# A one-core transformer layer chain: attention a's opening reordered, its gated keys turned a step later, and two phase ends taken out

### What does this kernel compute?

```python
# attention a, x normalised, H = 16 heads in groups of 4, KV = 4, D = 128
q = hidden @ Wq; k = hidden @ Wk; v = hidden @ Wv; g = k
qs, ks = softmax(q, -1), softmax(k, -1)
gl = log_sigmoid(g) / 16
sq, sk = rotary(q), rotary(k)
S = S * exp(gl_t) + ks_t v_t^T          # state, step by step over tokens
o_gla = qs_t @ S
y = softmax(causal(sq @ sk^T * D**-0.5)) @ v
x = x + (0.5 * y + 0.5 * o_gla) @ Wo
# then
x = x + ffn(layernorm(x))               # ternary weights, sigmoid(x1) * x2
x = x + attn_b(layernorm(x))            # mxfp4 codes * scales, 16 heads, plain softmax
x = x + ffn(layernorm(x))
```

### Which lines change?

Six things are moved; all that is computed stays.

1. The gated keys of the next batch (`turn_keys(j, 1)`) were turned at the end of the step with `s % 4 == 2`, right behind the rotated keys. Now they are turned at the begin of the step with `s % 4 == 3`, behind the turn of the queries, on TensorE, ScalarE and VectorE alike. The list `turned` follows, so the bank of each turn and what it waits for follow too.
2. On VectorE `row_sums(s, (2, 3))` moves from the begin of a step to the end of the one in front, ahead of `gated_queries`.
3. In the opening the gate of span 0 is computed and split a step earlier on ScalarE and VectorE, the gated queries of step 0 move behind the turn of the queries, and the statistics of tiles 8 to 11 are measured at s = -4.
4. The input of batch 2 is fetched right behind that of batch 1, and batch 3 behind the second query tile.
5. In attention b the statistics of four tiles leave step 1: two stay at the end of it, two go to step 3, with what follows them.
6. The two FFN phases and attention b no longer end with `over()`; their semaphores are cleared once, at the end of the program, before one barrier. Attention a keeps its own.

```diff
@@ the end of ffn_phase and of attention_b_phase
-        ph.over()
+        return ph
@@ attention_a_phase
+        def gated(s):
+
+            return [(s + 1) // TPB] if (s + 1) % TPB == 0 and has(s + 1) else []
...
             turned += [("q", s + 1)] if has(s + 1) else []
+            turned += [("k", j, 1) for j in gated(s)]
             turned += [("p", s, h) for h in range(GRP) if fills(s, h)] if has(s) else []
...
-            turned += [("k", k, 0), ("k", k, 1)] if r == 3 else []
+            turned += [("k", k, 0)] if r == 3 else []
@@ sync
                 fetch_batch(1)
+                fetch_batch(2)
...
-                    if u in (("q", 0), ("q", 1)):
-                        fetch_batch(2 + u[1])
+                    if u == ("q", 1):
+                        fetch_batch(3)
@@ tensor
-                def turn_keys(k):
-                    pe.wait_ge(s_krot.sem, s_krot.at(k))
-                    for n, src in enumerate((krot, ke)):
-                        bank = t_bank("k", k, n)
-                        if n == 1:
-                            pe.wait_ge(s_kg.sem, s_kg.at(k, TPB - 1))
-                        pe.wait_ge(*t_free("k", k, n))
-                        for c in range(TPB):
-                            ins = pe.transpose(bank[:, c * P:(c + 1) * P], src[:, c, :], g.ident[:, :])
-                        ins.then_inc(s_tk.sem)
+                def turn_keys(k, n):
+                    src, bank = (krot, ke)[n], t_bank("k", k, n)
+                    if n == 0:
+                        pe.wait_ge(s_krot.sem, s_krot.at(k))
+                    else:
+                        pe.wait_ge(s_kg.sem, s_kg.at(k, TPB - 1))
+                    pe.wait_ge(*t_free("k", k, n))
+                    for c in range(TPB):
+                        ins = pe.transpose(bank[:, c * P:(c + 1) * P], src[:, c, :], g.ident[:, :])
+                    ins.then_inc(s_tk.sem)
...
                     if has(s + 1):
                         turn_queries(s + 1)
+                    for j in gated(s):
+                        turn_keys(j, 1)
                     if has(s):
                         turn_past(s, 0)
...
                     if r == 3:
-                        turn_keys(k)
+                        turn_keys(k, 0)
@@ scalar
                 def high_keys(k):
+                    ac.wait_ge(s_kg.sem, s_kg.at(k, TPB - 1))
+                    ac.wait_ge(s_u.sem, s_u.at(k * TPB - 2))
...
                     if has(s - 1):
                         weigh_values(s - 1)
+                    for j in gated(s):
+                        turn_gated_keys(j)
...
-                    if r == 2:
+                    if r == 2 and k > 0:
                         log_gate(k)
...
-                    if s in (0, 4):
-                        norm.deviations(ac, 2 + s // 4)
+                    if s in (-2, 4):
+                        norm.deviations(ac, 2 if s < 0 else 3)
...
-                    if r == 2:
+                    if r == 2 and k > 0:
                         split_gates(k)
...
                     if r == 3:
                         turn_keys(k)
-                        turn_gated_keys(k)
...
+                    if r == 1 and k == 0:
+                        log_gate(k)
+                        split_gates(k)
@@ vector
-                    if has(s):
-                        row_sums(s, (2, 3))
-                    if 0 <= tile < TILES and tile % TPB == 0:
-                        norm.inverse(ve, tile // TPB)
-                        norm.normalise(ve, tile, x_tile(g, tile))
                     if has(s + 1):
                         turn_queries(s + 1)
                     if has(s - 1):
                         weigh_values(s - 1)
+                    for j in gated(s):
+                        turn_gated_keys(j)
+                    if 0 <= tile < TILES and tile % TPB == 0:
+                        norm.inverse(ve, tile // TPB)
+                        norm.normalise(ve, tile, x_tile(g, tile))
+                    if s == -1:
+                        gated_queries(0)
...
                     if r == 2:
-                        gate_of(k)
+                        if k > 0:
+                            gate_of(k)
                         max_k(k)
...
                     if r == 1:
                         values(k, 1)
+                        if k == 0:
+                            gate_of(k)
+                    if s == -4:
+                        measure(range(2 * TPB, 3 * TPB))
...
                     if r == 3:
                         turn_keys(k)
-                    if r == 3:
-                        turn_gated_keys(k)
                     if has(s + 1):
                         linear(s + 1)
-                    if has(s + 2) and r != 2:
+                        row_sums(s + 1, (2, 3))
+                    if has(s + 2) and r != 2 and s > -2:
                         gated_queries(s + 2)
...
-                    if -3 <= s < 4:
-                        measure({-3: (8,), -2: (9, 10), -1: (11,)}.get(s, (12 + s,)))
+                    if 0 <= s < TPB:
+                        measure((3 * TPB + s,))
@@ attention_b_phase, scalar
-                    if s == 1:
-                        norm.deviations(ac, 2)
...
+                    if s == 3:
+                        norm.deviations(ac, 2)
@@ attention_b_phase, vector
-                    if s == 1:
-                        for i in range(2 * TPB, 3 * TPB):
-                            norm.statistics(ve, i, x_tile(g, i + TPB))
...
-                    if s == 1:
-                        norm.inverse(ve, 2)
...
+                    if s in (1, 3):
+                        for i in (2 * TPB + s - 1, 2 * TPB + s):
+                            norm.statistics(ve, i, x_tile(g, i + TPB))
...
+                    if s == 3:
+                        norm.inverse(ve, 2)
@@ build_program
-                ffn_phase(nc, g, "ffn1", wt, w_dram, None, pair)
-            attention_b_phase(nc, g, a, pair, w_dram)
+                parts = [ffn_phase(nc, g, "ffn1", wt, w_dram, None, pair)]
+            parts.append(attention_b_phase(nc, g, a, pair, w_dram))
...
-            ffn_phase(nc, g, "ffn2", wt, w_dram, out)
+            parts.append(ffn_phase(nc, g, "ffn2", wt, w_dram, out))
+
+        nc.clear_and_free_semaphores([x for part in parts for x in part.sems])
+        nc.all_engine_barrier()
```

### What does the profiler show before the change?

One profiled execution on the slowest core, in us unless ns is written; L12 is line 12 of the kernel. 1 busy time (PEld: TensorE's weight loads), 2 busy tenths in 40 slices (PEclk: granted clock), 3 DMA queues, 4 the chain that ended last, 5 costly groups with the idle time before them and its releaser, 6 DMA issues. The chain is left out here.

```text
span 2832.9 us, 44944 instructions
## 1 busy us (share of the span) xinstructions
PE 2730.7 (96%) x15401; PEld 2335.6 (82%) x15401; DVE 1878.3 (66%) x3749; ACT 1376.2 (49%) x3345; POOL 796.1 (28%) x725
## 2 busy tenths in 40 slices
PE   6899999999999998999899999999999999999999
PEld 5788888888888887888788888888888888887887
DVE  6777777777777775445666666676766666675443
ACT  4666666666666663334344444444444444443332
POOL 3455666666666661100112010010101010000000
PEclk8999999999999999999999999999999999999999
DMA  5334232322333204100013010111111020002000
GB/s 187 111 105 132 82 134 83 118 91 83 104 99 107 90 23 140 35 1 0 1 34 81 7 38 24 23 38 23 38 23 38 14 47 1 1 12 112 16 15 30
DMA packets 94016, 165.99 MB, mean 59 GB/s; under 512 B 10160, under 2 KB 50656, under 8 KB 93792
## 3 DMA queue, kind: packets, MB, share of 16 engines
q1 hardware_dynamic: 93792, 163.12, 18.9%
HBM read 141.85 MB, written 21.23 MB: 58 GB/s over the span
## 5 line engine op out<-in xcount | busy, mean ns | idle before, releaser
L1583 POOL TENSOR_TENSOR ab_w_lo<-ab_w_raw,ab_w_hi 128x1024 fp32r<-128x1024 f32 x16 | 40.4, 2522 | 917.9 <-ACT ab_w_hi L1578 917.9
L1867 ACT ACTIVATE ab_prob<-psum,ab_ng 128x512 f32<-128x512 f32 x256 | 176.5, 689 | 227.6 <-DVE ab_ng L1960 224.4
L326 DVE TENSOR_TENSOR ffn_hid<-ffn_gate,psum 128x512 f32<-128x512 f32 x88 | 60.5, 687 | 205.6 <-PE psum L85 202.3
L1089 ACT ACTIVATE aa_prob<-psum,aa_mx 128x128 f32<-128x128 f32 (+3 forms) x256 | 132.5, 524 | 124.0 <-DVE aa_mx L1299 123.8
L1974 DVE TENSOR_TENSOR ab_pt_lo<-psum,ab_pt_hi 128x512 fp32r<-128x512 f32 x256 | 164.0, 682 | 34.9 <-ACT ab_pt_hi L1873 34.8
L699 POOL TENSOR_SCALAR aa_prob<-aa_prob,aa_ri 128x128 f32<-128x128 f32 (+3 forms) x256 | 142.7, 569 | 157.4 <-DVE aa_ri L1305 157.4
L85 PE MATMUL psum<-g_xt_hi,aa_xs 128*128 128x512 f32 x512 | 178.7, 409 | 5.3 <-DMA aa_xs<-xt_dram 2.9
L1957 DVE TENSOR_REDUCE ab_mx<-psum 128x1 f32<-128x512 f32 x256 | 175.5, 686 | 0.3 <-DVE ab_ng L1960 0.3
L1873 ACT ACTIVATE ab_pt_hi<-psum 128x512 fp32r<-128x512 f32 x256 | 138.9, 597 | 61.8 <-PE psum L1747 61.7
L85 PE MATMUL psum<-ab_xt_hi,ab_w_hi 128*128 128x512 f32 x384 | 152.0, 396 | 3.2 <-DVE ab_xt_lo L165 3.2
L85 PE MATMUL psum<-ab_xt_lo,ab_w_hi 128*128 128x512 f32 x384 | 151.7, 395 | 0.0
(11 more groups left out here) (315 smaller groups left out, 9267.4 us busy)
## 6 DMA issues: line engine op xcount, KB each, us to landing
aa_xs<-xt_dram SPq DMA_DIRECT2D x112, 512.0 KB, 4.3
aa_z_raw<-in_w SPq DMA_DIRECT2D x66, 256.0 KB, 4.0
w_dram<-g_w SPq DMA_DIRECT2D x33, 256.0 KB, 3.1
xt_dram<-aa_xs SPq DMA_DIRECT2D x16, 512.0 KB, 4.0
wt_a<-w_dram SPq DMA_DIRECT2D x6, 768.0 KB, 12.9
wt_b<-w_dram SPq DMA_DIRECT2D x6, 768.0 KB, 12.1
aa_stage<-in_Wo SPq DMA_DIRECT2D x16, 256.0 KB, 2.8
ab_w_raw<-in_wq_codes SPq DMA_DIRECT2D x8, 512.0 KB, 3.6
```

Of the source, the lines that this page charges most:

```text
L326: ve.tensor_tensor(hid[:, i % 2, :], gate[:, i % 2, :], x_bank(i, 1), ALU.mult).then_inc(s_hid.sem)
L1089: ac.activation(prob[:, h, 0:wide(n)], b_sc[:, h % 2, 0:wide(n)], ACT.Exp, bias=mx[:, h:h + 1], accum_out=rs[:, h:h + 1]).then_inc(s_exp.sem)
L1867: ac.activation(prob[:, t % 2, :], b_sc[t % 2][:, :], ACT.Exp, bias=ng[:, t:t + 1], scale=SCALE, accum_out=rs[:, t:t + 1]).then_inc(s_exp.sem)
```

### What were the times without the change?

| what | value |
|---|---|
| median of 3 runs | 2835.72 us (2834.38 to 2836.2) |
| profiled execution, its time | 2835.06 us |
| profiled execution, span | 2832.9 us |
| PE busy (TensorE matmul) | 2730.7 us, 96% |
| DVE busy (VectorE) | 1878.3 us, 66% |
| ACT busy (ScalarE) | 1376.2 us, 49% |
| POOL busy (GpSimd) | 796.1 us, 28% |
| mean granted TensorE clock | 0.991 |

### What was predicted before the run?

TensorE was taken to bound the kernel, busy about 97% of a batch's steps. Boundaries +37 us, opening -8, phase ends -4 and attention b -3 gave +22 us: 2858 us; 2857 us was predicted, range 2838 to 2871 us.

### Faster or slower?

New time over old: 1.0222, so slower.

The changed kernel takes 2899.93 us (median of 4 runs, 2899.42 to 2901.5) against 2835.96 us before: a ratio of 1.0222, with a 95% interval from 1.0208 to 1.0237. It is 64 us slower. The direction was forecast and the size was not: 2857 us was predicted, and the range ended at 2871 us.

A forecast was written before the change was run, and what follows sets the result against it.

The forecast's parts named there:

- The path of the prediction: At a batch's last chunk, the first past turn takes the queries' bank and waits for their low part ahead of the projection.
- the term of +37 us for the 15 boundaries: Start of a batch's last chunk: about 2.5 us more TensorE standstill at each of 15 boundaries, +37 us.
- a stall of 3.5 us: TensorE, ready at about 445.3 us, stands 3.5 us until VectorE ends the queries' low part near 448.8 us.
- 1.0 us of waits that go: Waits before the change at this boundary, about 1.0 us with that for the gated keys, were to go.
- The opening: First scores' 6.6 us wait for the queries' low part, and some 2 us from the earlier gate: together -8 us.
- The phase ends: Two of three phase ends, of 7.8 us in all, were to go: -4 us.
- Attention b: Attention b's one wait of 3.7 us behind four statistics was to give -3 us.
- The way named as the strongest to the other side: Earlier row sums, emptier VectorE: low part in time, boundaries cost nothing more, 2820 us; chance 0.13 of over 0.2% faster.

### Why the direction was right and the size was wrong

**The main cause.** The change turns the gated keys between the queries and the first past probabilities of a batch's last chunk. All turns share two banks in a fixed order, so the first past turn now falls on the queries' bank. It must wait for VectorE's low part of the queries, and it stands in TensorE's program ahead of a projection of about 3 us that waits for nothing. At 13 of the 15 boundaries of this kind TensorE stood 3.7 to 4.6 us there, at the other two 2.9 and 5.0 us, 59 us in all; the longest such wait before was 1.3 us. Behind such a stall the projection ran in part at half clock, and the 15 projections took some 23 us more than before. The changed kernel took 64 us more than the kernel before. With the gated keys' turn alone put back it took 3 us more (2841.8 against 2838.8 us on that chip), so 61 of the 64 us hang on it. With the turn alone moved on the kernel before it took 2883.1 us, 44 us more than before. With only the past turn put behind the projection, banks unchanged, the loss fell to 17 us (2855.4 us). With VectorE's gated queries put behind the low part it fell to 25 us (2863.8 us).

**The path of the prediction held.** It said that the first past turn takes the queries' bank and waits ahead of the projection, and that VectorE comes late because it does the gated queries first. All of that is in the timelines, at all 15 boundaries.

**The step that failed: the term of +37 us for the 15 boundaries.** It was made of a stall of 3.5 us less 1.0 us of waits that go, 2.5 us each. The 59 steps that hold these boundaries (steps 3 to 61) took 69 us more: TensorE was idle 51 us longer, and busy 19 us longer with the same matmuls. The term was too small by 14 us of idle time and by 19 us of slower work.

*The slower work was left out: the stall was priced at its length.* At one boundary the granted clock was 0.53 over the 3.5 us right behind the stall, where the kernel before has 1.00 throughout, and the projection took 4.11 us from its first matmul's start to its last one's, in place of 2.65. Over the 15 boundaries it took 3.7 to 4.8 us, some 23 us more in all. The steps with the stall have 65 us at half clock by the clock records, where they had none. The Trainium skill, on the page "TensorE: Matmul & The Clock Gate", section "HAM oscillation — how this bites in real kernels", describes the same pattern: waits in a loop drop the clock each time, and the work behind them pays half of the time spent at the low clock. The trace agrees with the pattern, and its price is lower, 23 us where half of 65 us is 32: some of the time at half clock lies in the stall itself (at one boundary from 261.7 us, with TensorE idle until 265.0).

*The stall came near its forecast by luck.* The prediction had TensorE ready 0.4 us behind the start of the queries' turn and the low part ended 3.9 us behind it. Measured were 1.8 and 5.4 us. It left out the gated keys' turn on TensorE itself (0.63 us, and 0.33 to 0.56 us of wait ahead of it). It let VectorE come 0.6 us earlier by the gated keys' low part, but the same turn also left TensorE's program ahead of this point. And it took the earlier row sums for harmless, or for a help. Of the 1.0 us of waits that went, 0.35 us had been for probabilities that GpSimd scales, and not for the gated keys. With the turn moved alone the stall was 2.90 us and the 59 steps had 33 us more idle time, a little under the forecast. The row sums brought it to 3.79 us and 51 us.

**What the row sums cost.** With them alone put back the changed kernel's loss was 38.5 us in place of 64.0 (2877.3 us). They make VectorE wait 0.29 us for an exponential at this point, take 0.1 us themselves, and set off the gated queries later against GpSimd's split of the gated keys, so that these take 2.64 us in place of 2.15. So the turn costs 44 us by itself and 61 us beside the earlier row sums.

**The gains were over-sized.** The opening was to give 8 us. The first scores came 1.0 us earlier than before, TensorE then stood 2.7 us for the gated queries, which VectorE now does last, and step 3 began only 0.1 us earlier. The queries' low part does come ahead of the gated queries there, as forecast. But the same change puts four statistics of VectorE ahead of a normed tile that TensorE turns before the gates, and TensorE stood 6.2 us until that tile was done. With these statistics at their old place, and the gated keys' turn put back, the first scores came at 46.7 us against 52.1 us before, a gain of 5.4 us; with the turn alone put back they came at 50.3 us. The kernel with both put back took 2837.5 us, the same as before within its interval (0.9994 to 1.0013), as its later steps lost what the opening gained.

The phase ends were to give 4 us and gave 1.4: TensorE still stands 1.6 and 2.2 us at the two changes of phase, where it stood 2.4 and 2.8, so most of that time is not the clearing and the barrier that were taken out.

Attention b was to give 3 us and gave none that can be told. Of the 4.5 us that came off between the two FFNs' first matmuls only 1.0 us is idle time of TensorE, less than the 1.4 us of the phase ends: the wait of 3.7 us for the keys is gone, and four waits for the output's low part, 4.3 us together, stand in the list of the changed kernel. The other 3.5 us are shorter busy time, as 6.8 us at half clock in this stretch have become none.

**The sum, put right.** The step boundaries cost 69 us in place of 37, and everything else gave 3 us in place of 15, in the profiles of the two kernels (2899.7 against 2832.9 us). The way named as the strongest to the other side, that an emptier VectorE brings the low part in time, occurred at none of the 15 boundaries.

### What carries over to other kernels?

Where several products take turns on a few banks in a fixed order, an insertion moves every product behind it to another bank; list for each what it now waits for, and what stands behind it in the program that could run meanwhile. Price a stall of TensorE with the slower work behind it: here the work behind 59 us of stalls took some 23 us more. An operation moved ahead on an engine is free only if what it waits for is done at its new place, and if what it pushes back does not fall beside work that slows it.

### What did the runs show of the hardware?

The clock's fall is not all or nothing with the length of the wait. One profile of each kernel, by its clock records, in attention a beyond 100 us:

| kernel | TensorE's stall at most boundaries | stretches at half clock | us at half clock |
|---|---|---|---|
| before | 0.68 us, behind the projection | 3 | 10 |
| gated keys' turn and opening's statistics put back | 0.78 us, behind the projection | 2 | 7 |
| gated keys' turn put back | 0.78 us, behind the projection | 4 | 17 |
| past turn behind the projection | 1.01 + 0.68 us | 5 | 24 |
| VectorE's gated queries later | 1.95 us | 7 | 31 |
| gated keys' turn moved alone | 2.90 us | 12 | 48 |
| row sums put back | 2.90 us | 13 | 55 |
| the full change | 3.79 us | 15 | 65 |

The counts change from one execution of a kernel to the next: the profiled one with the gated keys' turn moved alone took 2876.5 us at a mean clock of 0.986, the other three 2883 to 2885 us at 0.981 to 0.983.

The same four operations of VectorE, a product of two SBUF operands of 128x128 each, took 1.14 us or 2.64 us. The slow ones lay beside GpSimd's split of the gated keys (the changed kernel):

```profile
470.02 1.26 POOL L720 TENSOR_TENSOR aa_kg_lo<-aa_ke,aa_kg_hi 128x512 fp32r<-128x512 f32 x1 [5.45 <-ACT aa_kg_hi L1084]
471.26 2.03 POOL L728 TENSOR_SCALAR aa_z_tern<-aa_z_raw,aa_z_small 128x512 bf16<-128x512 f32 x1
```

The fast ones lay beside the ternary compare (the kernel with the gated queries later, GpSimd and then VectorE):

```profile
458.01 1.99 POOL L728 TENSOR_SCALAR aa_z_tern<-aa_z_raw,aa_z_small 128x512 bf16<-128x512 f32 x1
```

```profile
459.20 1.14 DVE L1298 SCALAR_TENSOR_TENSOR aa_qe<-aa_qe,aa_qinv,aa_grow 128x128 f32<-128x128 f32 x4
```

Of the four slow products the first took 0.35 us. The second began within 0.01 us of the split, took 1.42 us and ended 0.15 us behind it. The third began 0.09 us behind the start of the compare and took 0.77 us, and the fourth, in the middle of the compare, took 0.34 us. With the gated keys' turn moved alone the split met only the fourth product (1.35 us), and the four took 2.15 us. The Trainium skill, on the page "SBUF — State Buffer", section "SBUF: two separate sides", says that VectorE and GpSimd take a shared port pair in turn, for a whole instruction each, when VectorE reads two SBUF tensors and GpSimd reads SBUF too. The split agrees with that: the product beside it ends only when the split has ended. The compare does not: it reads SBUF, and 18 products that lay wholly inside compares in the kernel with the gated queries later took 0.35 us each. What makes the two GpSimd operations differ, and why the product at the start of the compare took 0.77 us, was not tried.
